# Attention on one core: value products of two key tiles issued with a pair's sum, and the softmax division done in the output stage

**Profiler page.** One profiled execution on the slowest core, in us unless ns is written; L12 is line 12 of the kernel. 1 busy time (PEld: TensorE's weight loads), 2 busy tenths in 40 slices (PEclk: granted clock), 3 DMA queues, 4 the chain that ended last, 5 costly groups with the idle time before them and its releaser, 6 DMA issues. The chain is left out here.

```text
span 3699.1 us, 68037 instructions
## 1 busy us (share of the span) xinstructions
PE 3594.5 (97%) x19536; PEld 2093.0 (57%) x19536; DVE 2322.7 (63%) x4925; ACT 1751.1 (47%) x3368; POOL 1579.9 (43%) x597
## 2 busy tenths in 40 slices
PE   7999999999997999999999999999999999999799
PEld 6887887887884444444444444444444444444387
DVE  6545545545545777777677677677677777777222
ACT  4333333333331555555555555555555555555521
POOL 1112112112113455555556555555555555555543
PEclk9999999999997999999999999999999999999999
DMA  4442342342344432232231231322322312300177
GB/s 151 119 121 81 118 122 81 117 123 81 116 124 92 103 78 47 50 81 55 50 78 47 62 70 40 77 51 54 79 47 50 79 47 61 78 10 10 49 263 254
DMA packets 219870, 315.89 MB, mean 85 GB/s; under 512 B 17632, under 2 KB 84192, under 8 KB 219488
## 3 DMA queue, kind: packets, MB, share of 16 engines
q1 hardware_dynamic: 211040, 294.46, 30.4%
q10 hardware_dynamic: 8448, 16.78, 1.2%
HBM read 176.43 MB, written 134.22 MB: 84 GB/s over the span
## 5 line engine op out<-in xcount | busy, mean ns | idle before, releaser
L813 ACT ACTIVATE probs<-scores_t 128x512 f32<-128x512 f32 (+3 forms) x2560 | 1225.1, 534 | 1056.0 <-PE scores_t L950 558.0
L788 POOL TENSOR_TENSOR probs<-probs 128x2048 f32<-128x2048 f32 (+1 forms) x320 | 1184.2, 3700 | 1070.2 <-ACT probs L813 1070.2
L869 DVE TENSOR_REDUCE m_part<-scores 128x1 f32<-128x512 f32 x1536 | 1015.4, 684 | 341.1 <-PE scores L934 336.2
L934 PE MATMUL scores<-k_stack,q_stack 96*128 96x512 f32 (+2 forms) x2560 | 986.0, 428 | 25.7 <-DMA v_group<-v_all 19.1
L950 PE MATMUL scores_t<-q_stack,k_stack 97*128 97x512 f32 (+2 forms) x2560 | 878.1, 393 | 25.5 <-issue 17.7
L934 PEld LDWEIGHTS scores<-k_stack,q_stack 96*128 96x128 f32 x2560 | 448.8, 194 | 721.9 <-DVE m_part L869 369.1
L874 DVE CUSTOM_DVE_ANT_0 junk<-scores,tri 128x128 f32<-128x128 f32 (+3 forms) x1024 | 488.3, 486 | 268.0 <-PE scores L934 266.6
L965 PE MATMUL o_ps<-probs,v_group 128*32 128x512 f32 (+3 forms) x5120 | 609.1, 548 | 3.1
L950 PEld LDWEIGHTS scores_t<-q_stack,k_stack 97*128 97x128 f32 x2560 | 492.7, 194 | 180.1 <-ACT probs L813 106.3
L210 POOL TENSOR_TENSOR x_block<-x_block,bias 128x512 f32<-128x512 f32 x68 | 137.3, 2048 | 626.4 <-DVE xn L328 626.4
L965 PE MATMUL s_ps<-probs,ones 128*32 128x512 f32 (+1 forms) x2560 | 313.7, 562 | 0.6 <-POOL probs L788 0.5
(11 more groups left out here) (87 smaller groups left out, 3301.6 us busy)
## 6 DMA issues: line engine op xcount, KB each, us to landing
q_stack<-q_hi SPq DMA_DIRECT2D x128, 256.0 KB, 4.4
k_stack<-k_hi SPq DMA_DIRECT2D x128, 256.0 KB, 5.5
x_block<-in_x SPq DMA_DIRECT2D x17, 1024.0 KB, 6.9
q_hi<-st_hi SPq DMA_DIRECT2D x64, 256.0 KB, 2.6
q_lo<-st_lo SPq DMA_DIRECT2D x64, 256.0 KB, 3.1
k_hi<-st_hi SPq DMA_DIRECT2D x64, 256.0 KB, 3.3
k_lo<-st_lo SPq DMA_DIRECT2D x64, 256.0 KB, 4.0
v_all<-v_st SPq DMA_DIRECT2D x64, 256.0 KB, 2.5
```

The lines of the kernel that those rows point to most:

```text
L788: nc.gpsimd.tensor_tensor(even[:, :, col:], even[:, :, col:], odd[:, :, col:], ALU.add)\
L813: nc.scalar.activation(pr[x % NPR][:, h, col:], sT[bank(x * HG + h, PAIR * HG)][:, col:], ACT.Exp, scale=SCALE).then_inc(ex_done, 1)
L869: nc.vector.tensor_reduce(dst, mx[s][:], AX_X, ALU.max).then_inc(mx_freed, 1)
L934: nc.tensor.matmul(dst[:, 0:w], qs[mpar][0:QK_ROWS, h, q0:q0 + P], ks[mpar][0:QK_ROWS, h, c * BLK:c * BLK + w], start=True, stop=True)\
```

**Starting point.**

| what | before |
| --- | --- |
| median of 3 runs | 3702.2 us (3691.57 to 3709.4) |
| span of the profiled execution | 3699.1 us |
| busy: TensorE (PE) | 3594.5 us, 97% |
| busy: TensorE weight loads (PEld, beside PE) | 2093.0 us, 57% |
| busy: VectorE (DVE) | 2322.7 us, 63% |
| busy: ScalarE (ACT) | 1751.1 us, 47% |
| busy: GpSimd (POOL) | 1579.9 us, 43% |
| mean granted TensorE clock | 0.982 |

**Computes.**

```python
def reference(x, W_q, W_k, W_v, W_o, b_o, W_r, W_k_ffn, W_v_ffn, mu_r, mu_k):
    xn = _layernorm(x)
    return x + attn(xn) + ffn(xn)

def attn(x):
    q, k, v = (einsum('bse,ae->bsa', x, W) split into 16 heads of 32 for W in (W_q, W_k, W_v))
    scores = jnp.einsum('bhqd,bhkd->bhqk', q, k)
    scores = jnp.where(causal, scores, -jnp.inf)
    w = jax.nn.softmax(scores / np.sqrt(32), axis=-1)
    ctx = jnp.einsum('bhqk,bhkd->bhqd', w, v)          # heads joined to 512 columns
    return jnp.einsum('bsa,oa->bso', ctx, W_o) + b_o

def ffn(x):                                            # x_prev: x shifted by one token
    xr = mu_r * x + (1 - mu_r) * x_prev
    xk = mu_k * x + (1 - mu_k) * x_prev
    return sigmoid(xr @ W_r.T) * (square(relu(xk @ W_k_ffn.T)) @ W_v_ffn.T)
```

**Patch.** TensorE no longer multiplies with the values in every step. In each even step x it issues the value products of steps x-2 and x-1 directly behind one another, and then the sum of the pair that began at step x-4; odd steps have score matmuls only. The planner that spreads the plain score chunks over the steps has new durations and five places in a step instead of six. ScalarE copies `s_ps` one step later. The inversion by VectorE and the multiplication by GpSimd leave the attention stage: the unnormalised `o_sb` is stored to `ctx_t`, and one row of `s_sb` for each head to a new array `sums`, in four small transfers. The output stage loads the sums of a batch as 128 x 256, inverts them on VectorE, stores them to `recips`, and for every block loads the reciprocals, each row broadcast over a head's 32 partitions (`r_raw`, as large as the block of `ctx_t`); VectorE multiplies the block with them before it is split. The loops over batches in the sync and vector queues of that stage are unrolled.

```diff
@@ share_out, planner
+        def matmul(w):
+            return max(w / 2.4, 165) + 22
+        def quads(n):
+            return 4 * (BLK - max(n - S0[unit(n)] - unit(n) * TT, 0) * P) / 2.4 + 45
...
-            pieces += [(qk, invert), (qk, 0), (4 * w / 2.4 + 70, 0), (qk, 0), (qk, 0),
-                       (4 * w / 2.4 + 70 if n % 2 else 0, 0)]
+            before = [(n - 4) % NSTEP, (n - 2) % NSTEP, (n - 1) % NSTEP]
+            pieces += [qk, qk, 330 + sum(quads(m) for m in before) if n % 2 == 0 else 0, qk, qk]
@@ attention, sync
-                    sp.wait_ge(on_done, g0 * NB + u + 1 + FIRST)
-                    sp.dma_start(ctx_t[...], o_n[u % 2][:]).then_inc(o_st[u % 2], 16)
+                    sp.wait_ge(o_cp, g0 * NB + u + 1)
+                    sp.dma_start(ctx_t[...], o_sb[u % 2][:]).then_inc(o_st[u % 2], 16)
+                    sp.wait_ge(s_cp, g0 * NB + u + 1)
+                    for h in range(HG):
+                        sp.dma_start(sums[bass.ds((g0 + par) * HG + h, 1), j * BLK:(j + 1) * BLK],
+                                     s_sb[u % 2][h * HD:h * HD + 1, :]).then_inc(s_st[u % 2], 16)
@@ attention, gpsimd
-                        pool.wait_ge(rc_done, (g0 * NB + u + 1) * TT)
-                        pool.wait_ge(o_st[u % 2], (g0 * NB + u - u % 2) * 8 + DMA_FIRST)
-                        nc.gpsimd.tensor_tensor(o_n[u % 2][:], o_sb[u % 2][:], s_sb[u % 2][:], ALU.mult)\
-                            .then_inc(on_done, 1)
@@ attention, scalar
-                    u = unit_ended(x - 2, last)
+                    u = unit_ended(x - 3, last)
@@ attention, vector
-                    for piece in range(TT):
-                        u = unit_ended(x - 2 - piece, last)
-                        if u is not None:
-                            dve.wait_ge(s_cp, g0 * NB + u + 1)
-                            sums = s_sb[u % 2][:, piece * P:(piece + 1) * P]
-                            nc.vector.reciprocal(sums, sums).then_inc(rc_done, 1)
@@ attention, tensor
-                    if x >= 1 and not (last and x > PAIR):
-                        weigh(g0, x - 1)
+                    if x % 2 == 0:
+                        if x >= 2 and not (last and x - 2 >= PAIR):
+                            weigh(g0, x - 2)
+                            weigh(g0, x - 1)
+                        if x >= 4 and not (last and x - 4 >= PAIR):
+                            total(g0, x - 4)
...
-                    if x >= 3 and x % 2 == 1 and not (last and x - 3 >= PAIR):
-                        total(g0, x - 3)
-                    if live:
-                        begin(5)
@@ project_out, sync
+                def load_sums(b):
+                    sp.dma_start(s_all[b % 2][:], sums[b * H:(b + 1) * H, :].rearrange("h (c t) -> (h c) t", c=P // H)
+                                 ).then_inc(s_ld[b % 2], 16)
+                def store_recips(b):
+                    sp.wait_ge(inverted, b + 1)
+                    sp.dma_start(recips[b * H:(b + 1) * H, :].rearrange("h (c t) -> (h c) t", c=P // H), s_all[b % 2][:]
+                                 ).then_inc(inv_st[b % 2], 16)
+                for b in range(2):
+                    load_sums(b)
...
+                store_recips(0)
...
                         for e in range(ET):
                             sp.dma_start(c_raw[s][:, e, :], ctx_t[...]).then_inc(c_ld[s][e], 16)
+                            sp.dma_start(r_raw[s][:, e, :],
+                                         recips[i * H + e * HG:i * H + (e + 1) * HG, j * BLK:(j + 1) * BLK]
+                                         .unsqueeze(1).to_broadcast([HG, HD, BLK])
+                                         ).then_inc(c_ld[s][e], 16)
@@ project_out, scalar
-                        act.wait_ge(c_ld[s][e], half * 16 + 16)
+                        act.wait_ge(weighed, n * ET + e + 1)
@@ project_out, vector
+                def invert(b):
+                    dve.wait_ge(s_ld[b % 2], (b // 2 + 1) * 16)
+                    nc.vector.reciprocal(s_all[b % 2][:], s_all[b % 2][:]).then_inc(inverted, 1)
+                def weigh(n):
+                    s = n % 2
+                    for e in range(ET):
+                        dve.wait_ge(c_ld[s][e], (n // 2 + 1) * 32)
+                        nc.vector.tensor_tensor(c_raw[s][:, e, :], c_raw[s][:, e, :], r_raw[s][:, e, :], ALU.mult)\
+                            .then_inc(weighed, 1)
```

More of the change, by code:

```diff
@@ L507, in _, with attention @@
                                 transposes(n + 1, range(2, ET))
-def attention(nc, q_hi, q_lo, k_hi, k_lo, v_all, ctx_t):
+def attention(nc, q_hi, q_lo, k_hi, k_lo, v_all, ctx_t, sums):
     NG = B * G
@@ L543, in share_out, with unit, width, place @@
         LATENCY = 250
+        def matmul(w):
+            return max(w / 2.4, 165) + 22
+        def quads(n):
+            return 4 * (BLK - max(n - S0[unit(n)] - unit(n) * TT, 0) * P) / 2.4 + 45
+        def unit(n):
+            return max(j for j in range(NB) if S0[j] <= n)
         pieces = []
         for n in range(NSTEP):
[L546 to L550, removed]
-            pieces += [(qk, invert), (qk, 0), (4 * w / 2.4 + 70, 0), (qk, 0), (qk, 0),
-                       (4 * w / 2.4 + 70 if n % 2 else 0, 0)]
+            r = n - S0[unit(n)] - unit(n) * TT
+            qk = matmul(max(BLK - max(r, 0) * P, 2 * P)) + (60 if r >= 0 else 0)
+            before = [(n - 4) % NSTEP, (n - 2) % NSTEP, (n - 1) % NSTEP]
+            pieces += [qk, qk, 330 + sum(quads(m) for m in before) if n % 2 == 0 else 0, qk, qk]
         entries = ENTRY[AHEAD:] + ENTRY[:AHEAD]
+        def width(x):
+            return BLK if x[3] < x[0] else (x[2] + 1) * P
         def cost(x):
-            return 200 if len(x) == 1 else 30 + (BLK if x[3] < x[0] else (x[2] + 1) * P) / 0.96
-        def place(rate):
+            return 200 if len(x) == 1 else 75 + width(x) / 0.96
+        def place(rate, slack):
             out, begun, now, dve, spare, freed, neg = [], 0, 0, 0, 0, [0] * NX, 0
-            for own, invert in pieces:
+            for own in pieces:
                 now += own
-                dve = max(dve, now) + invert if invert else dve
-                spare += own * rate - invert
+                spare += own * rate
                 first = begun
@@ L566, in place @@
                     x = entries[begun]
-                    if now < max(freed[-NX] + LATENCY / 2, neg + LATENCY / 2 if len(x) == 1 else 0):
+                    ready = max(freed[-NX] + LATENCY / 2, neg + LATENCY / 2 if len(x) == 1 else 0)
+                    if now + slack < ready:
                         break
+                    now = max(now, ready)
                     spare -= cost(x)
-                    mm = P / 2.4 if len(x) == 1 else max(BLK if x[3] < x[0] else (x[2] + 1) * P, 2 * P) / 2.4
-                    now += mm
+                    now += P / 2.4 if len(x) == 1 else matmul(max(width(x), 2 * P))
                     dve = max(dve, now + LATENCY) + cost(x)
@@ L578, in place @@
             return out
[L580 to L583, removed]
+        for slack in range(0, 1000, 50):
+            for percent in range(50, 150):
+                out = place(percent / 100, slack)
+                if out[-1][1] >= AHEAD + NENT:
+                    return out
         return out
@@ L643, in attention @@
         s_sb = [sb(f"s_sb{s}", [P, BLK]) for s in range(2)]
-        o_n = [sb(f"o_norm{s}", [P, BLK]) for s in range(2)]
         tri = sb("tri", [P, BLK])
@@ L662, in attention @@
         o_st = [sem(f"o_stored{s}") for s in range(2)]
+        s_st = [sem(f"s_stored{s}") for s in range(2)]
         cst0 = sem("const_base")
@@ L676, in attention @@
         s_cp = sem("s_copied")
-        rc_done = sem("recip_done")
-        on_done = sem("o_norm_done")
         with nc.Block() as block:
@@ L707, in _ @@
             def _(sp):
-                start_counters(sp, [on_done], o_st)
+                start_counters(sp, [], o_st + s_st)
                 for j in range(NB):
@@ L720, in store_o @@
                     par, j = divmod(u, NB)
-                    sp.wait_ge(on_done, g0 * NB + u + 1 + FIRST)
-                    sp.dma_start(ctx_t[bass.ds((g0 + par) * P, P), j * BLK:(j + 1) * BLK], o_n[u % 2][:]
+                    sp.wait_ge(o_cp, g0 * NB + u + 1)
+                    sp.dma_start(ctx_t[bass.ds((g0 + par) * P, P), j * BLK:(j + 1) * BLK], o_sb[u % 2][:]
                                  ).then_inc(o_st[u % 2], 16)
+                    sp.wait_ge(s_cp, g0 * NB + u + 1)
+                    for h in range(HG):
+                        sp.dma_start(sums[bass.ds((g0 + par) * HG + h, 1), j * BLK:(j + 1) * BLK],
+                                     s_sb[u % 2][h * HD:h * HD + 1, :]).then_inc(s_st[u % 2], 16)
                 def body(g0, last):
@@ L755, in _ @@
                     sp.wait_ge(o_st[s], NG * NB // 2 * 16 + DMA_FIRST)
+                    sp.wait_ge(s_st[s], NG * NB // 2 * HG * 16 + DMA_FIRST)
             @block.gpsimd
@@ L789, in at @@
```

(55 more changed lines are left out.)

**Predicted.** The prediction took TensorE to set the pace in attention and to bind the output stage. Its terms, -120 (turns) - 10 (inversions) + 15 (bunching) + 33 (output stage), gave -82 us: 3620 us, range 3550 to 3700.

**Outcome.** The kernel now needs 2.6% more time.

The changed kernel takes 3796.66 us (3795.87 to 3800.6) against 3703.68 us before, a ratio of 1.0265 (95% interval 1.0243 to 1.0286): slower by 93 us between the medians, where 3620 us was forecast. The two traces split it into two parts of opposite sign.

The account below looks back on a forecast made before the run.

Parts of the forecast that it names:

- four transfers a block instead of three: Output stage: the broadcast reciprocals add a fourth equal transfer, raising the DMA share from 0.75 to about 1.0; counted 25 us slower.
- a longer start: Output stage: load, inversion, store and load ahead of the first block, counted as 8 us slower.
- The saved turns of TensorE: Attention: 640 fewer turns to the side-by-side products and back, at 0.19 us each, 120 us faster; at most 160 us.
- the term for bunching: Attention: a group of three full products lasts about 2.8 us, longer than three banks feed VectorE or ScalarE; perhaps 15 us slower.
- The inversions: Attention: removing 240.6 us of inversions from VectorE gets score banks freed sooner; counted 10 us faster.
- the waits for the maxima: Attention: weight loads waited 369.1 us on the maxima, claimed to be mostly hidden behind running matmuls.
- The way to a slower time: Turns' cost mostly waiting for exponentials or maxima, plus starved engines and DMA-bound output blocks: about 3770 us; slower given 0.08.
- starved engines: Attention, in the slower case: the longer group starves VectorE and ScalarE in 320 places by 0.2 us.
- output blocks bound by DMA: Output stage, in the slower case: DMA-bound blocks add 70 us.

**Why the prediction was wrong.**

**The main cause: the reciprocals' broadcast loads ran on 4 of 16 DMA engines, in a queue order that made everything wait for them.** The output stage went from 197.5 to 351.0 us, +153.5; that is the whole loss, since attention became 53.7 us shorter. With the new order of products alone, and the division and output stage left as they were, the kernel took 3694.3 us against about 3706 before; only with the division moved was it 3796.7. With the loads cut for 16 engines, all sums inverted early and the queue reordered, 105 us of it came back (3691.9).

**The failed step: four transfers a block instead of three, counted as 25 us.** The prediction took a broadcast load for any other load and added its bytes to 16 engines. The outermost dimension of that load is the four heads. While only such loads ran, the DMA share was 0.26 at 96 GB/s, a quarter of the 388 GB/s that all engines reached in the kernel before. The four engines carry 262 KB of reciprocals a block each, besides a sixteenth of the other three transfers, 3 x 65.5 KB: 459 KB at 24 GB/s, about 19 us, an estimate from these rows, and 19.5 us lay between output stores in the mean, away from the batch boundaries. The matmuls of a block need about 11. The page "DMA: Bandwidth & Descriptors" of the Trainium skill has the rule (section "Why a DMA increments its semaphore by 16 and not by 1"): a transfer uses the largest number of engines up to 16 that divides the slowest dimension of both sides, here 4. The trace agrees, with the share of 0.26, and so does the same load cut the other way, one for each head with 32 partitions outermost, which alone brought 3751.0 us, 46 us less.

**A second limit of nearly the same length lay behind the first.** VectorE had the weighing of block n+1 ahead of the additions of block n, so a store left only when the next block's loads had landed, and the sync queue held the loads of block n+3 until that store had landed. The prediction put this wait at nothing. In the trace this loop took 39.4 us for two blocks. Cutting it alone, by issuing the loads ahead of that wait, gave 5 us (3792.0), since the four engines still needed their 19 us; cutting the loads for 16 engines and inverting all sums early gave 63 us (3734.0), and the loop then held a block at 16.5 us; with the loop cut as well it was 3691.9 us. The reordering doesn't show its worth while the other limit stands: 5 us and 42 us for the same edit. Cutting the loads for 16 engines shows 46 us by itself.

**The rest of the 153.5 us.** Inverting every batch ahead of the first block gave about 20 us (3774.2), the price of three boundaries at which loads waited for an inversion that stood behind additions. What no repair here removed is about 50 us (247.4 against 197.5): DMA is at a full share with 297 GB/s, and 13.8 us lie between stores instead of about 11.3. Over the 15 distances between 16 stores that is some 37 us, for the fourth transfer that the prediction did count, at 25 us and with a DMA share of about 1.0. The other part is a longer start. From the stage's first transfer to its first matmul were 9.3 us before and 21.2 after; 8 us had been forecast for that addition and 12 came.

**The saved turns of TensorE were real, and somewhat larger than forecast.** The prediction priced a turn to the side-by-side products and back at 0.19 us net, 120 us for 640 turns. Adding up, over 1300 to 3300 us, most of attention, what lies between the starts of successive matmuls beyond their columns (1/2.4 ns a column, 1.67 for four heads side by side), and scaling to 640 steps:

| us beyond the columns, per 640 steps | before | order alone | changed kernel |
| --- | --- | --- | --- |
| side-by-side products, with the turns to and back | 287 | 113 | 102 |
| between score matmuls | 291 | 450 | 414 |
| sum against before | | -15 | -62 |

The first row fell by 174 to 185 us, 0.28 us a turn. Some of that only changed rows: with 640 fewer turns there are some 640 more distances from one score matmul to the next, and such a distance stood 0.056 us above its columns before, 36 us in all. Without these the turns gave back 138 to 149 us, 0.22 to 0.23 us each. The Trainium skill's page "TensorEngine Tiling (Array Packing)" says, under "Key Properties", that a change of tiling mode drains TensorE; the trace agrees that a turn costs, by the 0.22 to 0.28 us above.

**What failed in attention was the term for bunching, 15 us.** The second row grew by 123 us in the changed kernel and by 159 with the inversions still on VectorE; without the 36 us that only changed rows, 87 and 123 us. Of the 87 us some 70 lie ahead of transposed scores, whose banks ScalarE empties, and under 20 ahead of plain chunks, whose banks VectorE empties; with the inversions on VectorE it was nearly 80 and nearly 50. With a group of 2.7 us, ScalarE ran out of scores and stood idle for 3.3 us, then had eight exponentials of 0.52 us in a row, 4.15 us, in which TensorE waited for banks; weight loads of the transposed scores waited 207.8 us for ScalarE. TensorE was not the only engine that set the pace in attention, though it was booked as busy for 97%. That it is ScalarE is read from these waits; no run with shorter exponentials was made.

**The inversions were worth more than 10 us.** With them on VectorE the joined products gave 5.4 us by the start of the output stage (11 us by the medians of the times), without them 53.7: 43 to 48 us for 240.6 us of VectorE time (and GpSimd's multiplications, which went with them). The prediction called the waits for the maxima mostly hidden; they were not, once the products came in groups. What the inversions cost in the old order was not tried.

In sum: forecast -120 - 10 + 15 for attention, -115, measured about -54; forecast +33 for the output stage, measured +153.5. The way to a slower time that the prediction named, starved engines (320 places by 0.2 us, so 64 us) and output blocks bound by DMA (70 us), had the right places. But on 3702 us these terms make 3836 and not the 3770 that it gave, and the turns' cost was not mostly waiting, as it supposed; that 3770 lies near the measured 3796.7 is luck.

**What to carry to other kernels.**

Price a new transfer by its shape before its bytes: with four heads outermost it has four engines, and those four also delay every other transfer. When work is put into a stage, draw the loop of queues through it (what stands behind the new wait on the same engine, and what waits for that), because where two limits are nearly equal, mending one of them shows only a part of what it is worth. A busy share of 97% on a pipelined engine leaves room for waits; distances between starts show who else sets the pace.

**What the runs showed of the hardware.**

- A full DMA share did not always move the same bytes. With all repairs the output stage moved 297 GB/s at a share of 1.02; the stage of before moved 258 GB/s at 0.75 and, with the new order alone, 259 at 0.73, which would be 344 and 355 at a full share. The cause is open: in the changed kernel too, with the reciprocals still on four engines, four us at a share of 1.05 moved 278 GB/s, so it isn't only that 16 engines read the same rows.
- The waits cost TensorE its clock as well: the granted clock was 0.98 of 2.4 GHz over the output stage before (3540 to 3699 us) and 0.87 after, where TensorE stood idle between blocks; in the changed kernel, matmuls of 512 columns behind such a pause were 0.43 us apart (from 3509.8 us on, granted clock 0.50, the 1.2 GHz level), and 0.23 us some microseconds later.
- An inversion costs VectorE about 7 ns a column at both lengths that occur here (0.94 us for 128 x 128, 1.74 us for 128 x 256). All sums together need 7 us in the output stage in place of 240.6 in attention, because one row a head is inverted and not its 32 copies.
